# Moving work around the last heads of a mixture-of-experts kernel: three low parts to VectorE, one routing unit forward, first experts ahead of the second transposes

## The diff under test

It does six things, all between head 27 and the first experts.

1. `y_low` of heads 29, 30 and 31 moves from GpSimd to VectorE. For 29 and 31 it stands inside `routing_chosen`, behind the first choice (`between=`); for 30 ahead of `routing_places`.
2. Unit 6 (heads 24 to 27): `routing_exp` stands at the end of head 28 on ScalarE instead of the start of 29; `routing_records` directly behind `routing_chosen`; `places(6)` on TensorE behind `base(28)` instead of ahead of `base(29)`; its stores on GpSimd directly behind the marks of units 7 and 8.
3. `places(7)` stands inside `base(31)`, ahead of its third pass, instead of ahead of `base(31)`; `routing_exp(7)` behind `ar_evac(30)` instead of ahead of it.
4. SyncE reads the numbers of six pages, instead of four, before it waits for the records.
5. The fourth page of batch 1 is issued by ScalarE's queue, as for the later batches.
6. `transpose_gated(1)` stands behind `experts(0)` instead of ahead.

```diff
@@ SyncE
-            first_pages = [page_of(sp, s) for s in range(SB)]
+            first_pages = [page_of(sp, s) for s in range(2 * SB - 2)]
             records_ready(sp)
...
-                for j in range(SB - (b >= 2)):
-                    load_page(sp, SB * b + j, first_pages[j] if b == 0 else None)
+                for j in range(SB - (b >= 1)):
+                    s = SB * b + j
+                    load_page(sp, s, first_pages[s] if s < len(first_pages) else None)
@@ GpSimd
-                if h + 1 < H:
+                if h + 1 < Y_LAST:
                     y_low(h + 1)
...
-                if h >= H - 2:
-                    store_records(NU - 3, 4 * (i - 2), 4 * (i - 2) + 4)
-                elif gr >= 1 and i >= 2:
+                if gr < NG - 1 and gr >= 1 and i >= 2:
                     store_records(gr - 1, 3 * (i - 2), 3 * (i - 2) + 3)
...
-                if h == H - 3:
+                if h == H - 4:
                     for u in (NU - 2, NU - 1):
                         record_rows(u)
-            for u in (NU - 2, NU - 1):
+            for u in (NU - 3, NU - 2, NU - 1):
                 store_records(u, 0, UNITS[u][1] * NQ)
@@ ScalarE
-                if i == 1 and gr:
+                if i == 1 and gr and gr < NG - 1:
                     routing_exp(gr - 1)
-                if h == H - 1:
-                    routing_exp(NU - 2)
...
+                if h == H - 4:
+                    routing_exp(NU - 3)
+                if h == H - 1:
+                    routing_exp(NU - 2)
...
-            for b in range(2, 4):
+            for b in range(1, 4):
                 load_page(act, SB * b + SB - 1)
@@ VectorE
+            def y_low(h):
+                dve.wait_ge(y_hi, h + 1)
+                if h == Y_LAST:
+                    dve.wait_ge(y_lo, h)
+                v.tensor_tensor(yT[h % 2][1][:, :, :], y32[h % 2][:, :, :], yT[h % 2][0][:, :, :].bitcast(F32),
+                                ALU.subtract).then_inc(y_lo, 1)
...
-                if h == H - 2:
-                    routing_chosen(NU - 2)
+            head_out(H - 5)
+            u_low(H - 2)
+            y_mask(H - 3)
+            routing_chosen(NU - 3, between=H - 3)
+            routing_records(NU - 3)
+            head_out(H - 4)
+            y_mask(H - 2)
+            u_low(H - 1)
+            y_low(H - 2)
+            routing_places(NU - 3)
+            head_out(H - 3)
+            y_mask(H - 1)
+            routing_chosen(NU - 2, between=H - 1)
+            head_out(H - 2)
             routing_records(NU - 2)
@@ TensorE
                 for a, b in ((0, 0), (0, 1), (1, 0)):
+                    if a and places_of is not None:
+                        places(places_of)
...
-                if h == H - 1:
-                    places(NU - 2)
-                base(h)
+                base(h, places_of=NU - 2 if h == H - 1 else None)
+                if h == H - 4:
+                    places(NU - 3)
...
-                if b + 1 < NBATCH:
+                if 0 < b < NBATCH - 1:
                     transpose_gated(b + 1)
...
                 experts(b, numbers)
+                if b == 0:
+                    transpose_gated(1)
```

More of the change, by code:

```diff
@@ L1455, in top, with routing_chosen @@
                 ch.after(v.tensor_tensor(roh[:, 0:n, q, :], marks[:, 0:n, :], over(rmark[:, 0:n], n), ALU.is_equal))
[L1457 removed]
+            def routing_chosen(u, between=None):
                 h0, n = UNITS[u]
@@ L1463, in routing_chosen @@
                 top(0, n, lg)
+                if between is not None:
+                    y_low(between)
                 ch.after(v.scalar_tensor_tensor(rest, roh[:, 0:n, 0, :], -3e38, lg, ALU.mult, ALU.add))
@@ L1518, in _ @@
             y_mask(0)
-            for h in range(H):
+            for h in range(H - GH):
                 gr, i = h // GH, h % GH
@@ L1899, in places, with base @@
                 last.then_inc(pf_ps, 1)
-            def base(h):
+            def base(h, places_of=None):
                 pe.wait_ge(y_lo, h + 1)
@@ L1939, in _ @@
                     prepare(h - 1)
-                if gr and i == 1:
+                if gr and gr < NG - 1 and i == 1:
                     if gr == 1:
```

2 lines of the change are left out of this document (1 added, 1 removed).

## The computation

```python
x = x + L0_ffn(L0_cond(x, ...), ...)        # x is 128 batch rows x 32 heads x 512
x = x + L1_ffn(L1_cond(x, weight, adapter_ids), ...)

# L0_cond: y = causal convolution of each head with its own kernel of 512 + x * D, masked by a length
# L0_ffn:
base_out = einsum('bsi,oi->bso', y, base_w) + base_b
res_hidden = einsum('bsi,ri->bsr', y, A)                 # 64 numbers a token
logits = einsum('bsi,ei->bse', y, router_w)              # 16 experts
topw, topi = top_k(softmax(logits), 2); topw /= sum(topw) + 1e-6
delta = einsum('bse,bsr,eor->bso', combine, res_hidden, B)
return base_out + delta * 0.5
# L1_cond: x @ weight[adapter_ids].T ;  L1_ffn: a dense layer behind a test of 64 centroids
```

## Where the time went without the edit

| | before |
|---|---|
| median of three runs | 668.88 us (667.63 to 672.76) |
| the profiled execution's own time | 671.61 us |
| its span, first to last instruction | 669.9 us |
| mean granted TensorE clock in it | 0.954 |
| busy: PE, DVE, ACT, POOL | 594.5, 405.9, 188.6, 390.6 us |
| heads end, experts begin, second layer begins | about 237, 266, 396 us |

### Its profile

One profiled execution on the slowest core, in us unless ns is written; L12 is line 12 of the kernel. 1 busy time (PEld: TensorE's weight loads), 2 busy tenths in 40 slices (PEclk: granted clock), 3 DMA queues, 4 the chain that ended last, 5 costly groups with the idle time before them and its releaser, 6 DMA issues.

```text
span 669.9 us, 11395 instructions
## 1 busy us (share of the span) xinstructions
PE 594.5 (89%) x3437; PEld 498.6 (74%) x3437; DVE 405.9 (61%) x854; ACT 188.6 (28%) x359; POOL 390.6 (58%) x399
## 2 busy tenths in 40 slices
PE   0879999999999886979999686997788998999995
PEld 0769999999999843546677465886667887788884
DVE  6748767666766871646668642488754335556562
ACT  4413423223222112223434221333223222111110
POOL 4311364574576672546667759487865640488776
PEclk9989999999999997979999797899789999899998
DMA  6776566648895144876668869799986771266641
GB/s 193 188 221 178 155 148 217 197 139 252 267 266 137 72 121 163 262 230 206 200 232 271 298 234 362 231 345 358 328 291 230 248 238 49 96 221 242 208 154 71
DMA packets 93307, 142.69 MB, mean 213 GB/s; under 512 B 29256, under 2 KB 45998, under 8 KB 92226
## 3 DMA queue, kind: packets, MB, share of 16 engines
q1 hardware_dynamic: 77442, 100.62, 50.1%
q0 software_dynamic: 12992, 40.71, 15.7%
q10 hardware_dynamic: 2816, 0.63, 0.5%
HBM read 90.84 MB, written 52.93 MB: 215 GB/s over the span
## 4 chain that ended last, share of the span: by engine, by line
PE 57%; DMA 13%; DVE 9%; POOL 7%; SPq 6%; issue 5%; ACT 1%; POOLq 0%; DVEq 0%; ACTq 0%
PE acc L1909 15%; PE acc L2112 14%; PE work L1862 8%; DMA x_by_tile<-x_rows 4%; PE bcast L2006 3%; DMA cond_w<-in_L_cond_weight_dram 3%; PE work L2067 2%; DMA two_rows<-expert_deltas_sorted 2%; PE acc L2006 2%; PE bcast L2101 2%; PE bcast L1967 2%; PE work L1848 2%; PE acc L2039 2%; DMA gated_by_expert<-fill_records 2%; SPq L582 2%
## 5 line engine op out<-in xcount | busy, mean ns | idle before, releaser
L854 POOL TENSOR_TENSOR yT_lo<-y_masked,yT_hi 128x512 fp32r<-128x512 f32 x32 | 42.1, 1317 | 75.1 <-ACT yT_hi L1027 74.9
L1650 DVE TENSOR_TENSOR x1T_lo<-work,x1T_hi 128x512 fp32r<-128x512 f32 x66 | 45.3, 688 | 55.3 <-ACT x1T_hi L1145 55.1
L891 POOL DMA_INDIRECT gated_by_expert<-records,record_places x64 | 62.8, 982 | 17.6 <-issue 17.0
L1145 ACT ACTIVATE x1T_hi<-work 128x512 fp32r<-128x512 f32 x66 | 39.2, 596 | 105.1 <-PE work L2067 104.9
L1862 PE MATMUL work<-uT_hi,hankel 128*128 128x512 f32 (+3 forms) x256 | 64.8, 326 | 1.1 <-DVE y_masked L1419 1.1
L1610 DVE TENSOR_TENSOR x_group<-acc,base_b_bc 128x512 f32<-128x512 f32 x80 | 51.5, 680 | 19.8 <-PE acc L2041 19.8
L929 POOL DMA_INDIRECT expert_deltas_sorted<-x_group,two_rows x36 | 36.8, 1021 | 23.0 <-DVE x_group L1610 15.7
L1862 PEld LDWEIGHTS work<-uT_hi,hankel 128*128 128x128 f32 x256 | 45.8, 189 | 4.2 <-issue 1.3
L2112 PE MATMUL acc<-merged_w_hi,x1T_hi 128*128 x156 | 46.4, 420 | 1.5 <-DVE ffn_bias_hi_and_lo L1705 1.5
L1909 PE MATMUL acc<-base_a_router_hi,yT_hi 128*128 128x296 f32 x256 | 44.1, 316 | 3.3 <-POOL yT_lo L854 3.3
L929 POOL DMA_INDIRECT expert_deltas_sorted<-x_group,records_of_slots x32 | 31.5, 986 | 26.3 <-DVE x_group L1610 19.6
(11 more groups left out here) (354 smaller groups left out, 1411.7 us busy)
## 6 DMA issues: line engine op xcount, KB each, us to landing
hankel<-k_rev SPq DMA_DIRECT2D x32, 512.0 KB, 6.4
x_group<-in_x_dram SPq DMA_DIRECT2D x32, 256.0 KB, 3.8
cond_w<-in_L_cond_weight_dram SPq DMA_DIRECT2D x32, 256.0 KB, 4.4
x_rows<-x_base_sorted SPq DMA_DIRECT2D x31, 256.0 KB, 4.2
x_by_tile<-x_rows SPq DMA_DIRECT2D x31, 256.0 KB, 4.4
two_rows<-expert_deltas_sorted SPq DMA_DIRECT2D x14, 512.0 KB, 5.0
cond_w<-expert_deltas_sorted SPq DMA_DIRECT2D x13, 512.0 KB, 5.3
merged_w_lo_place<-expert_deltas_sorted SPq DMA_DIRECT2D x12, 512.0 KB, 5.7
```

The lines of the kernel that those rows point to most:

```text
L854: g.tensor_tensor(yT[h % 2][1][:, :, :], y32[h % 2][:, :, :], yT[h % 2][0][:, :, :].bitcast(F32), ALU.subtract).then_inc(y_lo, 1)
L891: g.indirect_dma_start(rec_dram, bass.IndirectOffsetOnAxis(ap=place_u[to][:, m:m + 1], axis=0), both[:, m, :], None, bounds_check=last_pla ...
L1145: a.activation(xts[t % 2][0][:, :, :], wb[t % 2][:, :], ACT.Copy).then_inc(xd_hi, 1)
L1650: v.tensor_tensor(xts[t % 2][1][:, :, :], wb[t % 2][:, :].rearrange("p (k b) -> p k b", k=LB), xts[t % 2][0][:, :, :].bitcast(F32), ALU.su ...
```

## Expected

TensorE holds 57% of the chain, but late lists and SyncE's loads stop it in batch 3 until 291.59. The block lands 4.2 us sooner, clock gain not counted: 668.88 − 4.2 = 664.7 us, range 660.5 to 670.

## On the chip

Run time went down by 0.86%.

The changed kernel takes 664.95 us (median of 20 runs, 656.87 to 669.69), the kernel before 668.21 us (20 runs beside them). The ratio is 0.9914, 95% interval 0.9887 to 0.9942: 5.7 us less, give or take 1.9. The ratio goes by the fast runs alone, without the four slowest of the changed kernel's 20; over all runs the medians are only 3.3 us apart, so the size of the gain is known to a few us. The profiled execution took 663.84 us (span 662.1, mean clock 0.961), that of the kernel before 671.61.

A forecast was written before the change was run, and what follows sets the result against it.

The forecast's parts named there:

- The sum: Batch 3 on TensorE: block 4.2 us sooner, stop ends at 287.4, lasting 1.4 instead of 3.54; 668.88 − 4.2 = 664.7.
- rival B: TensorE's clock holds everywhere, past all three short stops: 661.8 us (660 to 663), chance 0.29.
- Part 1: Low parts on VectorE: it gets back some 0.4 us for each of three; the port rule could take 0.7 us.
- Part 2: Unit 6: TensorE waits 1.1 us ahead of `places(6)`; GpSimd's first store comes 4.1 us sooner, last fill at 252.3.
- Part 3: `base(31)`: the 1.93 us stop and its clock fall go; it ends 2.5 us sooner, table complete at 251.2.
- Part 4: SyncE: six reads take 4.4 us, to 255.6; raw weights and blocks 4.5 us sooner, bounds 2.5 to 4.5.
- Part 5: ScalarE's third page: its pages end at 261.0, so `gated_high(0)` can start 1.5 us sooner.
- part 6: First experts: `experts(0)` 3.4 us sooner, second transposes 0.9 later; all about 2.0 sooner from batch 1's last `delta_out`.
- The block: Block load that batch 3 waits for: lands 4.2 us sooner, at 285.3 instead of 289.5.
- Rival C: Raw weights and blocks meet expert stores, or SyncE starts no sooner; gain hidden: 668 us (666.5 to 670), chance 0.21.
- Rival D: Second transposes late behind `experts(0)`, so TensorE reaches batch 3 late: slower, 671.5 us (670 to 674), chance 0.08.

The follow-up runs named there:

- d2: The kernel before with only block loads 2 and 3 moved ahead of the last megabyte of raw weights on SyncE's queue: 664.72 us, ratio 0.9920.
- a2: The changed kernel with parts 4 and 5 undone (four reads ahead of the records, fourth page of batch 1 on SyncE again): 666.63 us, ratio 0.9987.
- a4: The changed kernel with `places(6)` back ahead of `base(29)` on TensorE: 663.25 us, ratio 0.9924.
- b3: The changed kernel with four reads ahead of the records instead of six, ScalarE's third page kept: 663.07 us, ratio 0.9915.
- a3: The changed kernel with parts 1 to 3 undone (heads as before), parts 4 to 6 kept: 664.15 us, ratio 0.9931.
- b1: The kernel before with part 6 alone (first experts ahead of the second transposes): 669.46 us, ratio 0.9971.
- a1: The changed kernel with part 6 undone (second transposes ahead of the first experts again): 661.8 us, ratio 0.9889.
- f1: The changed kernel with `places(6)` ahead of `base(29)`, blocks 2 and 3 ahead of the last raw weights, GpSimd's first wait later: 656.38 us, ratio 0.9821.
- f2: f1 with part 6 undone, so the second transposes stand ahead of the first experts: 654.19 us, ratio 0.9749.
- b2: The changed kernel with `places(7)` ahead of `base(31)` again instead of inside it: 665.3 us, ratio 0.9896, six runs.

## Looking back

### Why the prediction was right, and where it was not

The forecast was 664.7 us, measured are 664.95; by the ratio, the 668.88 us that it started from become 663.1. The mechanism it named, SyncE's load path up to the blocks, is shown by d2 (the blocks alone give the same) and supported by a2 (without SyncE's parts almost all is gone, in a profile with one long landing). The sum is partly luck. I took the block to end TensorE's stop at 287.4 and TensorE to arrive at 286.0, which leaves a stop of 1.4 us. On the same scale the stop would have ended at 286.7 (4.9 us sooner), and TensorE arrived just then (283.94 + 2.76 = 286.7), so there was no stop and the clock held, which was rival B. Against that, of the 6.6 us at `experts(4)` 1.6 were given back later, which no case had. Why they were given back was not tried.

*Part 1* held: no `r_onehot` of 1.2 us is left. The Trainium skill (SBUF — State Buffer, SBUF: two separate sides) has a VectorE operation with two SBUF inputs and a GpSimd operation that reads SBUF exclude each other; no hold of GpSimd's stores by the low part of head 31 can be seen, their steps stay 1.29 us. So the 0.7 us that the rule could have taken from the gain was not lost. These stores are DMA issues and not GpSimd arithmetic; whether that is the reason, no run shows.

*Part 2*: first store expected 4.1 us sooner, measured 3.5. The stop of 1.1 was 1.00. What I did not see is that the stop bought nothing there: with `places(6)` back at its old place the first store comes at the same moment, and the table 1.2 us sooner (a4).

*Part 3* had a wrong step: "with it the fall of the clock". That fall did not follow from the stop. Of four profiles with the heads as before and a stop of 1.92 to 1.97 us, three (a3, b1, d2) kept 1.00 and have the table at 33.5 to 33.6, not 35.0. So some 1.4 of the 2.4 us by which the table moved are no gain of the change, and the fall in the profile before had cost nothing at the first page either (38.7 against 38.7 to 38.8): the fills hid it.

*Part 4* had the right limit, with reads 0.84 us apart ((252.2 − 248.0) / 5) and not 0.73, so the first page came 0.4 us later than the 255.6 I gave (253.26 + 2.76 = 256.0). As a gain it fell (b3). *Part 5* is where most of SyncE's gain is (2.2 us with the two reads, a3), together with the slow issues that are gone (1.4, as taken). The sum said 4.5 us sooner at the raw weights and at the blocks, with bounds of 2.5 to 4.5. The raw weights were 4.1 sooner, the blocks 6.1, outside the bounds. The further 1.9 is the step that failed, that of *part 6*: I took it to be a gain of 2.0 us on TensorE, and no effect on SyncE. It is the reverse: 1.6 to 1.8 us on SyncE, whose last pages now run ahead of most expert stores (a1, b1, f1 against f2), and on TensorE a loss, of 2.4 us in a1 and 0.3 to 0.5 in the two other pairs.

*The block*: landing expected 4.2 us sooner, measured 4.9 (split 67.4 against 72.3). *Rival C* (contention takes it back) happened in part: from issue to landing 9.49 us instead of 8.31 took 1.2 of 6.1. In other profiles the same step was longer: in a2 it took 4.0 of 4.5 us, in b1 more than the 1.7 that were won. *Rival D* had its place right: second transposes at 266.25 on the scale of before, `delta_out` later, and in b1 a stop that ends later; but the blocks were late for another reason, not TensorE.

### What to carry to other kernels

When an engine stops for a load, first look at what is queued ahead of that load: moving two calls past one megabyte gave as much as six edits over five engines. Judge an order of work on one engine also by the stores that it releases: here the order that was slower on TensorE issued a load 1.6 to 1.8 us sooner, because the stores came later. Which of the two orders gives the shorter time stays open. Before two profiles are compared, line them up at the last place that the change cannot reach.

### What the runs showed of the hardware

The same stop is followed by either clock: 1.92, 1.97 and 1.97 us were followed by 1.00, 1.93 us by 0.50; in batch 3 a stop of 2.52 us (b2) kept it, and those of 3.54, 4.51, 4.99 and 5.98 us lost it. A page with its read on SyncE is not of fixed length: it took 1.09 us on a quiet stretch and 1.3 to 1.7 beside GpSimd's expert stores (a1). The 256 KB of a block took 8.2 to 12.4 us from issue to use with a megabyte queued just ahead, 5.1 and 5.2 us with it behind (f2, d2). And one store of 260 KB at the start took 6.4 to 12.2 us from issue to the end of GpSimd's wait for it; in all six profiles in which it took 11.3 or more, TensorE stood 2.06 to 3.68 us for the low part behind it, and B is 2.4 us or more later than in the four in which it took 9.3 to 10.4.
